# Sixteen-head attention inside a two-layer decoder: operands split once in feature-major form and put together per head by DMAs

## The chip, the cores and the metric

The kernel runs on one core of one Trainium2 chip. The metric is device time in microseconds (us). Before the change three runs gave 2409.03, 2409.72 and 2410.28 us, median 2409.72 us. The trace that is read below comes from a fourth, profiled execution of 2409.15 us, whose span (first to last recorded instruction) is 2407.4 us; the 1.75 us beside it are start and end of the program.

## The reference, cut to what matters

Two decoder layers work on one sequence x of 2048 rows and 256 features. Each layer has a self attention, a cross attention to a context of 1601 rows, and a feed-forward net, each followed by `layernorm(x + ...)`. Two of the six parts are softmax attentions with 16 heads of only 16 features, and these two are what the change is about:

```python
# layer 0, self attention, causal, 4 key/value heads shared by 16 query heads
q, k, v = bitlinear(x, Wq), bitlinear(x, Wk), bitlinear(x, Wv)
q, k = rotary(rms_norm(q)) * q_gain, rotary(rms_norm(k))
scores = where(causal, q @ k.T / sqrt(16), -inf)          # 2048 x 2048 per head
y = softmax(scores) @ v;  out = bitlinear(y, Wp)
# layer 1, cross attention, 16 key/value heads, masked keys
q, k, v = x @ q_w.T + q_b, ctx @ k_w.T + k_b, ctx @ v_w.T + v_b
scores = where(mask, -inf, q @ k.T / sqrt(16))            # 2048 x 1601 per head
out = softmax(scores) @ v
```

I call them attention 0 and attention 1. The other four parts are not changed.

## The kernel before, in words

Every engine has its own instruction stream, written out by hand in program order; engines meet only at counting semaphores. Rings of two PSUM buffers carry most hand-overs: `RA` (one bank each, emptied by ScalarE or VectorE) and `RD`/`RW` (one bank, or two banks side by side, emptied by VectorE).

To keep fp32 accuracy in bf16 matmuls, each query and key number is split into three bf16 parts (high, middle, low), and the six products that matter are stacked along the contraction: 6 x 16 = 96 rows (`SPL`). Row 96 carries the key mask, rows 97 and 98 the negated row maximum of the softmax in two bf16 parts, so the score matmul gives `q.k - max` at once. `QT[b]` and `KT[b]` hold one head in this form, [99 rows x positions].

One head runs through units (c, j): a block of 512 queries and a tile of 128 keys; 40 units per head in attention 0 (the causal half), 52 in attention 1. Per unit TensorE computes the scores (`scores`, L441, four 32-column strips of the array that work side by side), ScalarE takes the exponential (L970), and TensorE multiplies it with the values (`values`, L456, fp32). Between the units stand the steps that prepare the next head (`prep`, by the table `after` of `attention_plan`): steps 0 to 3 transpose the stacked keys and queries of that head on TensorE (L407, L411), VectorE copying the result into `KT`, `QT` (L1282, L1284); then 24 (attention 0) or 32 (attention 1) score blocks for the row maxima, each up to 128 x 1024 (matmuls L419, VectorE's max L1287); then VectorE forms the negated maximum `nm` (L1295 to L1297), TensorE transposes it in two steps (L429) and VectorE copies it into rows 96 to 98 of `QT` (L1290). Score block 0 of the next head waits for that copy. The result of a head comes out feature-major; ScalarE copies it (L974), TensorE transposes it (L467), VectorE divides by the sum of the softmax (L1302, L1303) into `Y`.

The stacks themselves are made ahead of each attention in token-major form: VectorE forms the parts (`split`, L1237 to L1243), ScalarE fills in the repeated slots (`fill_stack`, L952). SyncE (SP) issues only the loads of inputs and the store of the result; inside the attentions it issues nothing.

Of the kernel before, what the change touches and what calls it, by code (L numbers as in the profile page):

```python
# [19 lines left out]
ALU = mybir.AluOpType  # L20
# [23 lines left out]
KPITCH = 100  # L44
# [7 lines left out]
def attention_plan(causal, keys):  # L52
# [13 lines left out]
    n_prep = 4 + len(maxima) + 2  # L66
    n_units = len(units)
    after = [[] for _ in units]
    first = [[c for c, _, _ in units].index(c) for c in range(NC)]
    for m in range(4):  # L70
        after[m].append(("prep", m))
    after[4].append(("before", 1))


    lo_u, hi_u = 5, n_units - 7
    share = np.cumsum([0] + [QC - lo + 64 for _, _, lo in units[lo_u:hi_u]])
    cost = np.cumsum([0] + [w + 64 for _, _, w in maxima])
    for k in range(len(maxima)):
        u = int(np.searchsorted(share, cost[k] * share[-1] / cost[-1], side="right")) - 1
        after[lo_u + u].append(("prep", 4 + k))  # L80
    after[n_units - 4].append(("prep", n_prep - 2))
    after[n_units - 3].append(("prep", n_prep - 1))
    after[first[2] + 4].append(("out", 0))
    last = [4 * c + g if causal else tiles - 1 for c in range(NC) for g in range(4)]
    return dict(causal=causal, keys=keys, tiles=tiles, units=units, maxima=maxima, n_prep=n_prep,
                n_units=n_units, after=after, per_head=n_prep + 2, last=last, first=first,
                items=n_prep * H + 2 * H)
# [5 lines left out]
ACT_ITEMS = [("xiT", 4), ("z", T), ("o0", NC * H), ("yiT", 4), ("xT0", 8), ("kT", 8), ("pT", 4 * T),  # L93
             ("xT1", 8), ("wk", 4), ("xT2", 8), ("wq", 4), ("xT3", 8), ("o1", NC * H),
             ("xqT", 4), ("gam", 4), ("hT", T)]
DVE_ITEMS = [("attn0", A0["items"]), ("yo", T), ("vx", CT + 1), ("qx", 2 * T), ("down", T),
             ("q1", T // 2), ("kv1", CT + 1), ("attn1", A1["items"]), ("ff1", T)]
# [5 lines left out]
KV1 = [(j, (0, 1)) for j in range(CT - 1)] + [(CT - 1, (0,)), (CT - 1, (1,))]  # L103
# [31 lines left out]
def build(nc, a, out):  # L135
    ctx = ExitStack()
    with ctx:
# [22 lines left out]
        bx0 = sb("bx0", [P, 4])  # L160
        rows = sb("rows", [P, 5, D])
# [22 lines left out]
        def attention_buffers(off):  # L184
            bf = lambda o, n: at(off + o, n).bitcast(BF16)
            return dict(
                QT=[bf(0, 1024), bf(1024, 1024)], KT=[bf(2048, 1024), bf(3072, 1024)],
# [170 lines left out]
        def _(pe):  # L358
# [33 lines left out]
            def attention(A, B, ring_d, ring_o, st, pr, aug_ready, kv_of):  # L392
                U, NP, NR = A["n_units"], A["n_prep"], A["per_head"]

                def prep(m, h, b, n, slot):

                    if m == 4:

                        RW.emptied(pe, ring_d, n - 1)
                    if m == NP - 2:  # L400

                        pe.wait_ge(aug_ready, h + 1)
# [1301 lines left out]
```

## Time and profile before

| what | before |
|---|---|
| median of three runs | 2409.72 us |
| the profiled execution / its span | 2409.15 us / 2407.4 us |
| busy: TensorE, VectorE, ScalarE | 2057.1, 1609.8, 1088.1 us (85%, 67%, 45%) |
| chain that ended last, by engine | TensorE 74%, VectorE 20%, ScalarE 2% |
| the same by line | L419 13%, L441 11%, L456 11%, L1287 9% |
| attention 0: preparation / first maxima / 15 head periods / last head | up to 112 / to 146 / to 649 / to 673 us |
| attention 1: the same | 1409 to 1483 / to 1530 / to 2168 / to 2201 us |

The page gives shares of the whole span, and the whole span is many stages with different limits. So the table's last two lines are what to hold on to: two long stretches in which the same head pattern repeats 15 times, each with a preparation ahead of it. A head period is read as the distance between two equal events of neighbouring heads.

### The profile page before, as it was taken

The page shows a single profiled execution, that of the slowest core. Times are in us where ns is not written, and L with a number is a line of the kernel's source. Part 1 is how long each engine was busy: PE and PEld are TensorE (multiplying, and loading weights), DVE is VectorE, ACT ScalarE, POOL GpSimd, SP SyncE. Part 2 cuts the span into 40 slices and gives each one's busy share as a digit, 9 for nine tenths or more (in the row PEclk, how much of TensorE's full clock was granted, in tenths as well). Part 3 has the DMA queues.
Part 4 walks back from the last instruction along what each step waited for, and adds up shares of the span by engine and source line. Part 5 has one row for each costly group of instructions (what it writes and reads, how often), then busy time and mean ns, then how long its engine had stood idle before and what let it go on. Part 6 is the DMA issues. An engine that isn't in the chain of part 4 may idle for free.

```text
span 2407.4 us, 68655 instructions
## 1 busy us (share of the span) xinstructions
PE 2057.1 (85%) x31244; PEld 1310.3 (54%) x31244; DVE 1609.8 (67%) x2255; ACT 1088.1 (45%) x1967; POOL 36.4 (2%) x20
## 2 busy tenths in 40 slices
PE   2189999999959999798999976899999999995596
PEld 1046666666626666455444354455555555552496
DVE  5978777877664555322214466778888788884797
ACT  3336666666722232211000033377777777775233
POOL 0000000000000000000230000000000000000000
PEclk8579999999969999899999997799999999998798
DMA  3000000000010111200000001000000000000000
GB/s 118 0 2 3 3 3 3 3 3 3 3 67 28 59 63 41 79 0 0 0 1 0 1 0 44 2 3 3 3 3 3 3 3 3 3 3 2 1 0 36
DMA packets 6519, 36.14 MB, mean 15 GB/s; under 512 B 2032, under 2 KB 2544, under 8 KB 5360
## 3 DMA queue, kind: packets, MB, share of 16 engines
q1 hardware_dynamic: 6256, 32.09, 3.6%
q8 instruction: 232, 3.80, 0.6%
q14 instruction: 31, 0.25, 0.0%
HBM read 29.99 MB, written 2.10 MB: 13 GB/s over the span
## 4 chain that ended last, share of the span: by engine, by line
PE 74%; DVE 20%; ACT 2%; issue 2%; DVEq 1%; DMA 0%; ACTq 0%; SPq 0%
PE ps L419 13%; PE ps L441 11%; PE ps L456 11%; DVE mxp L1287 9%; PE ps L568 4%; PE ps L590 4%; PE ps L879 4%; PE ps L623 3%; PE ps L762 2%; PE ps L664 2%; PE ps L699 2%; PE ps L673 2%; PE ps L631 2%; PE ps L411 2%; PE ps L407 2%
## 5 line engine op out<-in xcount | busy, mean ns | idle before, releaser
L970 ACT ACTIVATE arena<-ps 128x512 f32<-128x512 f32 x1472 | 802.3, 569 | 444.8 <-PE ps L441 321.7
L1287 DVE TENSOR_REDUCE mxp<-ps 128x1 f32<-128x1024 f32 (+4 forms) x896 | 822.9, 954 | 83.0 <-PE ps L419 37.6
L441 PE MATMUL ps<-arena 99*32 99x512 bf16 (+3 forms) x5888 | 618.0, 369 | 8.3 <-DVE arena L1290 5.1
L456 PE MATMUL ps<-arena 128*32 128x128 f32 x11008 | 609.6, 274 | 0.1
L419 PE MATMUL ps<-arena 97*32 97x512 bf16 (+4 forms) x6656 | 485.0, 352 | 67.4 <-DVE mxp L1287 63.4
L456 PEld LDWEIGHTS ps<-arena 128*32 128x32 f32 x11008 | 327.7, 110 | 148.2 <-issue 7.9
L419 PEld LDWEIGHTS ps<-arena 97*32 97x32 bf16 x6656 | 161.0, 97 | 223.6 <-DVE mxp L1287 155.0
L441 PEld LDWEIGHTS ps<-arena 99*32 99x32 bf16 x5888 | 190.1, 95 | 65.9 <-ACT arena L970 23.8
L407 PE MATMUL ps<-identb,arena 128*99 128x128 bf16 x464 | 41.7, 236 | 76.0 <-DVE t L1272 66.4
L568 PE MATMUL ps<-arena 128*128 128x512 f32 (+1 forms) x256 | 92.1, 512 | 7.7 <-DVE X L1394 5.8
L590 PE MATMUL ps<-arena 128*128 128x256 f32 (+1 forms) x416 | 92.7, 380 | 1.6 <-ACT arena L1027 1.6
L879 PE MATMUL ps<-arena 128*128 128x128 f32 x768 | 91.9, 277 | 0.1
L879 PEld LDWEIGHTS ps<-arena 128*128 128x128 f32 x768 | 88.0, 192 | 0.3 <-ACT arena L1086 0.3
L590 PEld LDWEIGHTS ps<-arena 128*128 128x128 f32 (+1 forms) x416 | 77.8, 190 | 11.8 <-issue 1.9
L623 PE MATMUL ps<-XT,arena 128*128 x192 | 83.2, 593 | 1.0 <-ACT XT L931 1.0
L407 PEld LDWEIGHTS ps<-identb,arena 128*99 128x99 bf16 x464 | 32.3, 135 | 92.9 <-DVE t L1272 66.6
L1282 DVE COPY arena<-ps 99x1024 bf16<-99x1024 bf16 x64 | 41.0, 641 | 61.0 <-PE ps L407 61.0
L1027 ACT ACTIVATE arena<-ps 128x512 f32<-128x512 f32 x64 | 29.5, 512 | 115.4 <-PE ps L579 115.4
L1443 DVE TENSOR_SCALAR arena<-ps 128x512 f32<-128x512 f32 x32 | 22.1, 691 | 83.8 <-PE ps L664 83.8
L952 ACT ACTIVATE arena<-arena 128x2048 bf16<-128x2048 bf16 (+5 forms) x39 | 46.8, 1264 | 65.7 <-DVE arena L1243 65.7
L568 PEld LDWEIGHTS ps<-arena 128*128 128x128 f32 x256 | 45.4, 190 | 56.6 <-issue 54.1
L425 PE MATMUL ps<-causal_qk,identb 128*32 128x128 bf16 x1024 | 74.3, 224 | 0.0
(231 smaller groups left out, 2237.8 us busy)
## 6 DMA issues: line engine op xcount, KB each, us to landing
arena<-in_mask SPq DMA_DIRECT2D x16, 800.5 KB, 4.2
arena<-in_w_lin SPq DMA_DIRECT2D x1, 4096.0 KB, 12.3
arena<-in_w_ff SPq DMA_DIRECT2D x1, 2304.0 KB, 8.3
X<-in_x SPq DMA_DIRECT2D x1, 2048.0 KB, 8.4
out_x<-X SPq DMA_DIRECT2D x1, 2048.0 KB, 6.3
ctxT<-in_ctxT SPq DMA_DIRECT2D x1, 1664.0 KB, 8.8
wx<-in_wx SPq DMA_DIRECT2D x2, 768.0 KB, 10.2
ctxT<-in_w SPq DMA_DIRECT2D x1, 1024.0 KB, 4.8
```

What stands on the lines that cost most here:

```text
L407: last = pe.transpose(o16[0:KROWS, P * (j % 8):P * (j % 8) + P], B["k"][:, j, kv_of(h), 0:KROWS], identb[:, :])
L411: last = pe.transpose(o16[0:SPL, P * j:P * j + P], B["q"][:, 8 * (m - 2) + j, h, :], identb[:, :])
L419: last = pe.matmul(o[G * g:G * g + G, x:y], B["QT"][b][0:SPL + 1, P * t + G * g:P * t + G * g + G], B["KT"][b][0:SPL + 1, a0 + x:a0 + y], ...
L425: last = pe.matmul(o[G * g:G * g + G, w - P:w], identb[:, G * g:G * g + G], causal_qk[:, :], start=False, stop=True)
L441: last = pe.matmul(o[G * g:G * g + G, lo:QC], B["KT"][b][0:KROWS, P * j + G * g:P * j + G * g + G], B["QT"][b][0:KROWS, c * QC + lo:c * QC ...
L456: last = pe.matmul(o[32 * g:32 * g + 32, 0:P], B["V"][b][:, j, :], B["Pr"][u % 4][:, P * g:P * g + P], start=j == 0, stop=j == A["last"][4 ...
L568: last = pe.matmul(SC4[:, 512 * c:512 * c + w], qt0[u][:, k, :], kT0[:, k, 512 * c:512 * c + w], start=k == 0, stop=k == KD - 1)
L590: last = pe.matmul(o[:, 0:D], pT[u][0:w, j, :], v0[0:w, j, :], start=j == 0, stop=j == CT - 1)
L623: last = pe.matmul(o, w[:, k, P * m:P * m + P], XT[:, k, bass.ts(i, 512)], start=k == 0, stop=k == KD - 1)
L879: last = pe.matmul(bank[4 + half][:, P * m - 512 * half:P * m - 512 * half + P], slab[u][:, m, tap:tap + P], tap_diag[:, tap, m, :], start ...
L970: act.activation(B["Pr"][u % 4][:, lo:QC], SU[u % 2][:, lo:QC], ACT.Exp).then_inc(pr, 1)
L1287: last = dve.tensor_reduce(mxp[:, t, a0 // 1024:a0 // 1024 + 1], o[:, 0:w], AX.X, ALU.max)
```

## The change

- The parts are made once, feature-major: for attention 0 they are transposed to `FQ` and `fk_hm`, `fk_l` on TensorE after the split (`operand_transposes`), for attention 1 the projections themselves are computed feature-major (`k1`, `q1`) and split there. ScalarE makes the high and middle parts, VectorE the remainders.
- Per head SP puts `QT` and `KT` together by 12 DMAs from one place in SBUF to another, 16 rows x 2048 (or 1664) bf16 each, into one of three buffers (`NB = 3`) instead of two.
- The negated maxima are turned on VectorE (32 x 32 blocks) and brought into rows 97 and 98 of `QT` by four DMAs per head of 2 x 16 pieces of 32 bf16; SP issues them ahead of the loads of a later head. Row 96 of `KT` keeps the mask.
- The values' matmuls write all four query blocks of a head into one bank with the queries ordered so that VectorE's 32 x 32 transpose gives token-major rows: ScalarE's copies and TensorE's transposes of outputs go, one VectorE transpose per head comes. On the causal diagonal the values' matmuls become narrower.
- The maxima of the next head now spread over the units 0 to `n_units - 10` (before 5 to `n_units - 7`).
- The constant rows are filled by GpSimd (`pads`), before by VectorE.

```diff
@@ attention_plan
-    lo_u, hi_u = 5, n_units - 7
-    share = np.cumsum([0] + [QC - lo + 64 for _, _, lo in units[lo_u:hi_u]])
+    hi_u = n_units - 10
+    share = np.cumsum([0] + [QC - lo + 64 for _, _, lo in units[:hi_u]])
...
@@ SyncE
+            def load_queries(A, h):
+                done = A["ld_op"][h % NB]
+                for n, (row, times) in enumerate(((0, 3), (48, 2), (80, 1))):
+                    src = FQ[n][DH * (h % 8):DH * (h % 8) + DH, h // 8, :]
+                    for i in range(times):
+                        sp_.dma_start(QT[h % NB][row + DH * i:row + DH * i + DH, :], src).then_inc(done, 16)
+            def load_keys(A, h, parts, width):
+                for i, n in enumerate((0, 1, 2, 0, 1, 0)):
+                    sp_.dma_start(KT[h % NB][DH * i:DH * i + DH, 0:width], parts[n]).then_inc(A["ld_op"][h % NB], 16)
+            def load_maxima(A, h):
+                sp_.wait_ge(A["nm"], h + 1)
+                q = QT[h % NB][96:97, :]
+                for b in range(4):
+                    x = nmt[32 * b:32 * b + 32, :]
+                    y = bass.AP(tensor=q.tensor, offset=q.offset + pitch + 32 * b, ap=[[pitch, 2], [128, 16], [1, 32]])
+                    sp_.dma_start(y, x).then_inc(A["ld_nm"][h % NB], 16)
+            def operands(A, keys_of):
+                for h in range(NB):
+                    load_queries(A, h)
+                    keys_of(h)
+                load_maxima(A, 0)
+                for h in range(H):
+                    if h + 1 < H:
+                        load_maxima(A, h + 1)
+                    if h + NB < H:
+                        sp_.wait_ge(A["st"], (h + 1) * A["n_units"])
+                        load_queries(A, h + NB)
+                        keys_of(h + NB)
...
+            sp_.wait_ge(s["pads"], 13)
+            RA.all_emptied(sp_, "qk0")
+            operands(S0, keys0)
...
+            sp_.wait_ge(s["low_done"], 5 + 16)
+            operands(S1, keys1)
@@ TensorE
+                    if u == 0:
+                        pe.wait_ge(A["ld_nm"][h % NB], 16 * 4 * (h // NB + 1))
...
-                    for g in range(lo // P, 4):
-                        last = pe.matmul(o[32 * g:32 * g + 32, 0:P], B["V"][b][:, j, :],
-                                         B["Pr"][u % 4][:, P * g:P * g + P], start=j == 0,
-                                         stop=j == A["last"][4 * c + g])
+                    b0 = lo // P
+                    for g in range(4):
+                        last = pe.matmul(o[G * g:G * g + G, P * c + G * b0:P * c + P], V[h % 2][:, j, :],
+                                         Pr[u % 4].rearrange("p (b g i) -> p b g i", b=4, g=4)[:, b0:4, g, :],
+                                         start=j == 0, stop=u == U - 1 or A["units"][u + 1][0] != c)
...
@@ GpSimd
+                for b in range(NB):
+                    if b == 2 and count:
+                        pool.wait_ge(s["low_done"], 5)
+                    fill(KT[b][96:P, :], 1.0)
+                if count:
+                    for b in range(NB):
+                        fill(KT[b][96:97, :], 0.0)
...
@@ VectorE
+            rotate_block(0)
+            rotate_block(1)
+            take_rest(0)
+            for n in range(2, 5):
+                rotate_block(n)
+                take_low(n - 2)
+                take_rest(n - 1)
+            take_rest(4)
+            take_low(3)
+            take_low(4)
...
-                    elif m < 4:
-                        last = dve.tensor_copy(B["QT"][b][0:SPL, 1024 * (m - 2):1024 * (m - 1)], o16[0:SPL, 0:1024])
...
+                        dve.transpose(nmt, nmh).then_inc(A["nm"], 1)
+                def outputs(h):
+                    o = RA.to_empty(dve, ring_o, h)
+                    ch.wait()
+                    dve.transpose(Ot, o).then_inc(RA.free, 1)
+                    RA.emptied(dve, ring_o, h)
+                    o = Ot.rearrange("p (n d) -> p n d", d=32)
+                    ch.link(dve.reciprocal(recip, o[:, :, DH]))
+                    ch.mark(tt(Y[:, :, h * DH:h * DH + DH], o[:, :, 0:DH],
+                               recip.unsqueeze(2).broadcast_to([P, T, DH]), ALU.mult))
...
```

How the change moves the work is seen on three engines. First VectorE, one head of attention 0 before (`ps` is PSUM, `arena` the large SBUF buffer, `mxp` and `nm` the maxima, `XT` holds `Y`):

```order
L1287 TENSOR_REDUCE mxp<-ps 128x1 [waits dve_full] x11
L1295 TENSOR_REDUCE nm<-mxp 128x16 [waits dve_free]
L1296 CAST arena<-nm 128x16 [waits chain]
L1297 TENSOR_TENSOR arena<-nm,arena 128x16 [waits chain]
L1290 COPY arena<-ps 32x1024 [waits dve_full] x2
L1282 COPY arena<-ps 99x1024 [waits dve_full] x2
L1284 COPY arena<-ps 96x1024 [waits dve_full] x2
L1302 RECIPROCAL rden<-ps 128x8 [waits dve_full]
L1303 TENSOR_TENSOR XT<-ps,rden 128x8x16 [waits chain]
L1287 TENSOR_REDUCE mxp<-ps 128x1 [waits dve_full] x13
L1302 RECIPROCAL rden<-ps 128x8 [waits dve_full]
L1303 TENSOR_TENSOR XT<-ps,rden 128x8x16 [waits chain]
```

The same engine and place in the changed kernel:

```order
L1372 TENSOR_REDUCE mxp<-ps 128x1 [waits dve_full] x18
L1379 TENSOR_REDUCE nm<-mxp 128x16 [waits ld_nm0_1,dve_free]
L1380 CAST arena<-nm 128x16 [waits chain]
L1381 TENSOR_TENSOR arena<-nm,arena 128x16 [waits chain]
L1382 STREAM_TRANSPOSE arena<-arena 128x32 [waits chain]
L1372 TENSOR_REDUCE mxp<-ps 128x1 [waits dve_full] x6
L1387 STREAM_TRANSPOSE arena<-ps 128x512 [waits chain,act_full]
L1390 RECIPROCAL rden<-arena 128x16 [waits act_free]
L1391 TENSOR_TENSOR XT<-arena,rden 128x16x16 [waits chain]
```

Six copies between the two groups of maxima are gone, the outputs of a head come in one piece, and they now stand among the maxima (after the sixth) in full. Next SP, the stretch between attention heads, which before held nothing (the load after `keymask` was that of the feed-forward weights); in the changed kernel one head is:

```order
L347 DMA arena<-arena 2x16x32 [waits nm0]
L347 DMA arena<-arena 2x16x32 x3
L334 DMA arena<-arena 16x2048 [waits st0]
L334 DMA arena<-arena 16x2048 x5
L338 DMA arena<-arena 16x2048 x6
```

Four small DMAs wait for the maxima (`nm0`), twelve larger ones for the end of a head's scores (`st0`). Last TensorE at the seam of two heads of attention 0, before (L429 turns the maxima, L407 begins the next head's keys):

```order
L429 MATMUL ps<-identb,arena 32x128 [waits dve_free]
L429 MATMUL ps<-identb,arena 32x128 x7
L456 MATMUL ps<-arena 32x128 [waits p0]
L456 MATMUL ps<-arena 32x128 x3
L441 MATMUL ps<-arena 32x128 [waits p0]
L441 MATMUL ps<-arena 32x128 x3
L445 MATMUL ps<-causal_kq,identb 32x128 x4
L456 MATMUL ps<-arena 32x128 [waits p0]
L456 MATMUL ps<-arena 32x128 x2
L441 MATMUL ps<-arena 32x512 [waits p0,dve_free]
L441 MATMUL ps<-arena 32x512 x3
L445 MATMUL ps<-causal_kq,identb 32x128 x4
```

and in the changed kernel (L490 scores, L506 values, L469 maxima):

```order
L506 MATMUL ps<-arena 32x96 [waits p0]
L506 MATMUL ps<-arena 32x96 x3
L490 MATMUL ps<-arena 32x512 [waits p0,ld_nm0_2]
L490 MATMUL ps<-arena 32x512 x3
L494 MATMUL ps<-causal_kq,identb 32x128 x4
L506 MATMUL ps<-arena 32x64 [waits p0]
L506 MATMUL ps<-arena 32x64 x3
L490 MATMUL ps<-arena 32x384 [waits p0]
L490 MATMUL ps<-arena 32x384 x3
L494 MATMUL ps<-causal_kq,identb 32x128 x4
L469 MATMUL ps<-arena 32x128 [waits dve_free,ld_op0_0]
```

The transposes are gone, the first scores of a head wait for DMAs (`ld_nm0_2`), and the first maximum of the head after it follows two score groups later.

## Rows read from the trace of the kernel before

**Rows 1.** Windows by stage: us, busy (count) PE PEld DVE ACT POOL, PEclk, DMA.

```profile
146.00:649.40 503.40, 478.84 (x11572) 336.29 (x11564) 401.59 (x553) 318.43 (x674) 0.00 (x0) 1.00 0.01 3
1530.00:2168.50 638.50, 608.85 (x13917) 363.17 (x13917) 536.17 (x673) 459.00 (x853) 0.00 (x0) 0.99 0.01 3
```

**Rows 2.** VectorE in time, attention 0: start us, length us, line, operation, count [idle before].

```profile
299.31 11.32 DVE L1287 TENSOR_REDUCE mxp<-ps 128x1 f32<-128x384 f32 x11
...
311.12 0.23 DVE L1297 TENSOR_TENSOR arena<-nm,arena 128x16 bf16<-128x16 f32 x1
...
320.52 0.62 DVE L1287 TENSOR_REDUCE mxp<-ps 128x1 f32<-128x128 f32 x2 [0.40 <-PE ps L425]
```

**Rows 3.** VectorE in time, attention 1, one head.

```profile
1751.61 20.95 DVE L1287 TENSOR_REDUCE mxp<-ps 128x1 f32<-128x1024 f32 x21 [0.72 <-PE ps L419]
1772.48 0.20 DVE L1302 RECIPROCAL rden<-ps 128x8 f32<-128x8 f32 x1
...
1773.10 10.65 DVE L1287 TENSOR_REDUCE mxp<-ps 128x1 f32<-128x577 f32 x11
...
1794.03 20.94 DVE L1287 TENSOR_REDUCE mxp<-ps 128x1 f32<-128x1024 f32 x21 [0.72 <-PE ps L419]
```

**Rows 4.** Chain in order of time, attention 1: start us, length us, what.

```profile
1787.92 0.58 PE ps L407 x8
...
1789.85 0.22 PE ps L441 x4
...
1793.36 0.64 PE ps L419 x8
```

**Rows 5.** Groups by line: shapes, count, busy us, mean ns, idle before.

```profile
L1443 DVE TENSOR_SCALAR arena<-ps 128x512 f32<-128x512 f32 x32 | 22.1, 691 | 83.8 <-PE ps L664 83.8
L1526 DVE TENSOR_TENSOR arena<-ps,rows 128x256 f32<-128x256 f32 x13 | 5.5, 420 | 10.6 <-PE ps L837 10.6
L931 ACT ACTIVATE arena<-ps 128x1024 bf16<-128x1024 bf16 x8 | 7.8, 1020 | 46.8 <-PE ps L371 46.8
```

**Rows 6.** SP in time: four DMAs in a row.

```profile
986.53 1.81 SPq L338 DMA_DIRECT2D arena<-in_spread  x4
```

**Rows 7.** DMA issues: count, KB each, median us to landing; then landing of L338.

```profile
arena<-in_mask SPq DMA_DIRECT2D x16, 800.5 KB, 4.2
arena<-in_w_ff SPq DMA_DIRECT2D x1, 2304.0 KB, 8.3
DMA to landing us min/median/max: 12.7/12.8/13.0
```

**Rows 8.** ScalarE in time, last head of attention 1.

```profile
2187.92 5.49 ACT L970 ACTIVATE arena<-ps 128x512 f32<-128x512 f32 x10 [0.33 <-PE ps L441]
```

**Rows 9.** VectorE in time, preparation of attention 0.

```profile
62.57 1.22 DVE L1252 TENSOR_TENSOR arena<-arena 128x1024 f32<-128x1024 f32 x1
...
67.68 0.69 DVE L1237 CAST arena<-arena 128x1024 bf16<-128x1024 f32 x1
...
70.40 1.23 DVE L1243 TENSOR_TENSOR arena<-arena 128x1024 f32<-128x1024 f32 x1
...
107.98 1.76 DVE L1270 MEMSET arena<- 32x2048 bf16 x1 [0.48 <-issue]
...
116.85 0.62 DVE L1287 TENSOR_REDUCE mxp<-ps 128x1 f32<-128x128 f32 x2 [0.41 <-PE ps L425]
```

**Rows 10.** VectorE in time, preparation of attention 1.

```profile
1417.33 0.27 DVE L1503 MEMSET arena<- 128x256 uint32 x1
...
1489.04 1.89 DVE L1287 TENSOR_REDUCE mxp<-ps 128x1 f32<-128x1024 f32 x2 [1.15 <-PE ps L419]
```

**Rows 11.** Chain in order of time: fp32 matmuls of 512 columns.

```profile
1263.88 13.73 PE ps L699 x32
```

**Rows 12.** TensorE in time; then three windows as in rows 1.

```profile
757.73 2.84 PE L568 MATMUL ps<-arena 128*128 128x512 f32 x6 [1.92 <-DVE arena L1384]
...
755.00:785.00 30.00, 27.58 (x127) 19.56 (x127) 20.32 (x18) 10.12 (x15) 0.00 (x0) 1.00 0.24 82
...
1413.00:1421.00 8.00, 7.71 (x32) 4.90 (x31) 7.55 (x23) 4.17 (x8) 0.00 (x0) 0.61 0.00 0
...
1488.00:1527.00 39.00, 24.36 (x256) 6.56 (x256) 30.59 (x34) 0.00 (x0) 0.00 (x0) 0.50 0.00 1
```

More of the change, by code:

```diff
@@ L43 @@
 KROWS = SPL + 3
-KPITCH = 100
+NB = 3
 QC = 512
@@ L65, in attention_plan @@
             maxima.append((t, a, min(1024, end - a)))
-    n_prep = 4 + len(maxima) + 2
-    n_units = len(units)
+    n_units, n_max = len(units), len(maxima)
     after = [[] for _ in units]
[L69 to L72, printed above, removed]
-    lo_u, hi_u = 5, n_units - 7
-    share = np.cumsum([0] + [QC - lo + 64 for _, _, lo in units[lo_u:hi_u]])
-    cost = np.cumsum([0] + [w + 64 for _, _, w in maxima])
@@ L78, in attention_plan @@
[L78 to L87, printed above, removed]
+    hi_u = n_units - 10
@@ new lines, in attention_plan @@
+    share = np.cumsum([0] + [QC - lo + 64 for _, _, lo in units[:hi_u]])
+    cost = np.cumsum([0] + [w + 64 for _, _, w in maxima])
+    for m in range(n_max):
+        after[int(np.searchsorted(share, cost[m] * share[-1] / cost[-1], side="right")) - 1].append(m)
+    last = [4 * c + b if causal else tiles - 1 for c in range(NC) for b in range(4)]
+    return dict(causal=causal, keys=keys, tiles=tiles, units=units, maxima=maxima, n_max=n_max, n_units=n_units,
+                after=after, last=last, items=n_max * H)
@@ L212, in build @@
[L212 to L220 removed]
+        bf = lambda o, n: at(o, n).bitcast(BF16)
@@ L462, in outputs @@
[L462 to L475 removed]
+                    o = RA.banks[h % 2] if u else RA.to_fill(pe, ring_o, h)
@@ L1328, in attention @@
+                for m in range(M):
+                    maxima(m, 0)
+                for h in range(H):
+                    for u in range(U):
+                        if h < H - 1:
+                            for m in A["after"][u]:
+                                maxima(m, h + 1)
+                        if u == 4 and h:
+                            outputs(h - 1)
+                outputs(H - 1)
+                ch.wait()
                 RW.all_emptied(dve, ring_d)
-            attention(A0, b0, "attn0", s["aug0"])
+            attention(S0, "attn0", "o0")
@@ L1540, in _ @@
+            split_blocks(8)
+            for n, (j, x0, x1) in enumerate(VX):
+                o = RD.to_empty(dve, "v1", n)
+                tt(v_1[:, j, x0:x1], o[:, x0:x1], rows[:, 4, x0:x1], ALU.add).then_inc(RD.free, 1)
+            attention(S1, "attn1", "o1")
             with dve.Fori(0, T // 4) as i:
```

616 lines of the change are left out of this document (308 added, 308 removed).

## The prediction, made before the changed kernel had run

> **What bounds the kernel now.** I read first the windows by stage, then VectorE in time inside one head, then the chain there. The windows [rows 1] show two stretches of 503 and 638 us in which TensorE is busy 95% of the time at the full granted clock and VectorE 80 and 84%; ScalarE is at 63 and 72% and does not bind. Inside a head the picture splits. While the maxima run in attention 1, VectorE has no idle time: 21 maxima in 20.95 us, 11 more in 10.65 us [rows 3]. Between the last maximum of one head (1783.75) and the first of the next (1794.03) VectorE has 10.3 us with no maximum in them; attention 0 has the same seam, 310.63 to 320.52, 9.9 us [rows 2]. So a head period is a maxima stretch, bound by VectorE, plus a seam, bound by the chain nm, transposes, copies, next head's transposes. Attention 0: 23.7 + 9.9 = 33.55 us; attention 1: 32.1 + 10.3 = 42.42 us. Each counts 15 times.
>
> **The maxima stretch.** What goes: one of two output pieces (0.20 us reciprocal [rows 3] and about 0.3 us multiply): -0.5. What comes: one transpose of 128x512 from PSUM, which no row shows; the nearest is another VectorE pass over the same shape, 0.69 [rows 5]; a reciprocal of 16 columns, 0.25 with its hand-over; a multiply over 256 columns, 0.42 [rows 5]; hand-overs 0.1: +1.45. If the transpose ran at a quarter of that pass it would be 0.2, at half speed 1.4; I take 0.69. Net +0.9 per head, on the path, since VectorE is the bound there. In attention 0 VectorE waits for TensorE here and there; there the narrower values' matmuls and the pause of VectorE at the outputs give back about 0.3 (between 0 and 2). New stretches: 24.3 and 33.1 us. What hides the narrower matmuls' main gain is VectorE itself.
>
> **The seam.** Gone from TensorE: the 8-transpose groups of 0.58 us, such as [rows 4], four per head, the turned maxima and the outputs' transposes, with the six copies and the waits between them. What is late next is the path nm, DMA, score block 0. From the last maximum the three nm operations take 0.72 (310.63 to the end of [rows 2]'s middle row). Then the DMA path, D: a 128x32 transpose on VectorE, 0.2; SP's start, 0.05; four issues, where four DMAs of SP in a row took 1.81, so the fourth starts 1.36 after the first [rows 6]; its landing. Two loads that ran alone give the landing: 800.5 KB in 4.2 and 2304 KB in 8.3 us [rows 7], so 2.73 us per MB and 2.0 us that do not depend on size; plus 0.3 for small pieces. D = 3.9 us. No row shows a copy inside SBUF or pieces of 64 bytes, so I bound it: 2.25 from below (one landing, issues free), 13 from above (128 KB pieces that landed after 12.8 us behind a 4 MB load [rows 7]); I take 3.9 because it rests on the loads that ran alone. Nothing else is queued on SP then: the twelve loads of the head three later come behind, cost about 5.4 us of issue, and have a whole head to land. After landing, TensorE still does score block 0, one values group, score block 1 (0.22 each [rows 4]) and the first block of maxima (0.64 to VectorE's start): 1.3; in attention 0 the first blocks are narrow, 0.9. New seams: 0.72 + 3.9 + 0.9 = 5.5 and 0.72 + 3.9 + 1.3 = 5.9 us.
>
> Does anything end later than that? In the seam ScalarE has ten units: ten exponentials took 5.49 us, 0.54 each [rows 8]. TensorE fills the last maximum about 1.7 us before VectorE ends it in attention 1 (2.0 in attention 0), so by this path score block 0 could start 0.9 us before the DMA path lets it in attention 1, 2.3 us before in attention 0 (its last units are narrow). The DMA path ends last in both.
>
> Periods: 24.3 + 5.5 = 29.8 (-3.75) and 33.1 + 5.9 = 39.0 (-3.4). Over 15 heads each: -56 and -51 us.
>
> **The preparations.** Attention 0: at 62.6 us VectorE starts its rotations, 5.1 us each up to the first cast [rows 9]; five of them and ten subtractions of 1.23 [rows 9] make 38 us. But the last two blocks now wait in a ring: ScalarE makes two casts and three copies per block (1.02 each [rows 5]), and VectorE's last subtractions need casts that stand behind those copies in ScalarE's order; I count 11 us of such waits. VectorE ends at 111 us, where before it ended at 107.5. Then GpSimd fills four rows that wait for this end, one after the other; no row shows GpSimd filling, VectorE took 1.76 us for the same shape plus 0.38 between two [rows 9]: 8.6 us (between 2 and 17). Only then SP issues twelve loads (5.4) and the last lands 2.1 later: first maxima at 127.4, before 116.4 (the last of [rows 9], less 0.45 of TensorE). +11, and +1 for the first D against the transposes it replaces.
>
> Attention 1: VectorE is done with the layer norm at 1417.3 and the first maximum came at 1489.0 [rows 10]. Now TensorE's fp32 projections set the pace: 16 matmuls of 512 columns took 13.73 us [rows 11], two per block 1.72. Keys, six blocks left: 8.8 (two are narrow); transposes of x 8; queries, eight blocks, 14; values 12; hand-overs 2.5: first maximum at about 1463.5. The loads of the first head are covered by the values' projection. -25, +1 for D.
>
> Last heads: the chunk copies on ScalarE and two of the waits go, the transposed output comes at the end: -1 each. Elsewhere nothing moves on the path: the masks and feed-forward weights are issued some 16 us later but are needed 80 us after attention 0.
>
> **Sum.** -56 - 51 + 12 - 24 - 2 = -121 us on the profiled execution's 2409.15, which lies 0.6 below the median: 2288 us.
>
> **Rivals.**
>
> Four landings in a row. If the four DMAs of a head do not overlap, D is 0.25 + 4 x 2.0 = 8.25, 4.35 more in each of 30 seams: +130, so 2418, slower than before. It decides from D = 7.9 on. For it: no row shows such small pieces. Against it: the four DMAs of 128 KB were issued over 1.8 us and landed within 0.3 us of the same delay each [rows 6, 7], so they ran side by side. The Trainium skill, DMA: Bandwidth & Descriptors, section Rules for kernel authors, says to join many small transfers into a large one, since below 64 KB one pays mostly overhead; that speaks against this change, whose four pieces per head hold 2 KB each. By that page's fixed cost of about 2.0 us, paid four times, the sum would be the same 2418; by the rows it is paid once, behind the issues, and the sum is 2288.
>
> A quick DMA path. With D at 2.25 the seam in attention 0 shortens by 1.65; in attention 1 only by 0.9, as the exponentials then end last: -25 and -13, so 2250. For it: a copy inside the chip may land sooner than the loads that I fitted.
>
> The clock falls in the seam. TensorE would idle about 2.3 us per seam in attention 0 and 1 us in attention 1. After an idle of 1.92 us the window stood at full clock; after the idle ahead of the layer-1 transposes it stood at 0.61, and while the first maxima ran alone it stayed at the lower level for 39 us [rows 12]. If each seam costs what that longer idle did (0.61 over 8 us is 6 us at the lower level), up to 3 us are lost per head: +47 for attention 0 alone, +94 for both, 2335 to 2382. The Trainium skill, TensorE: Matmul & The Clock Gate, section HAM oscillation, describes just this: bursts of matmuls between DMA waits each start cold. By that rule the sum is 2335 to 2382; by the row with 1.92 us it is 2288.
>
> The values' moving operand is read slower. It now comes in runs of 32 numbers. If that doubled a values group (+0.22 us), TensorE, which has about 0.14 us to spare in two maxima of attention 1, would bind: over 92 units x 16 heads up to +324, less the spare, near 2490. No row shows such a read; nothing in the strips that already run side by side speaks for it.
>
> **How the numbers follow.** Forecast 0.50, quick path 0.20, clock 0.15, landings in a row 0.08, slow operand 0.04, the rest 0.03. About 0.2% is what the three runs can tell from no change. Faster: the first three and a little of the rest, 0.87; same 0.02; slower 0.11. The range runs from the quick path, with GpSimd at its quick end and attention 1's first maxima at the full clock (2238), to D = 6 with the slow end of the preparation (2288 + 63 + 9 = 2360) and, a little beyond, most of the clock's case (2370).
>
> **What would show it.** In the changed profile: VectorE idle 5 to 6 us between the last and the first maximum; score block 0 released by a DMA and not by ScalarE (else the quick path); the four small DMAs landing 3.7 us after the first issue; the granted clock 1.00 through the seams; the transpose of 128x512 near 0.7 us; a first maximum near 127 us in attention 0, and about 46 us between layer norm and first maximum in attention 1. It is wrong if periods are not near 29.8 and 39.0, above all if D is not between 3 and 5.

## The result, and the profile after

| | before | changed |
|---|---|---|
| median | 2410.00 us (4 runs, 2409.03 to 2410.43) | 2295.58 us (4 runs, 2295.32 to 2296.23) |
| ratio, 95% interval | | 0.9524 [0.9513, 0.9536] |
| profiled execution / span | 2409.15 / 2407.4 us | 2295.32 / 2293.5 us |

The change gains 114 us; 121 were forecast, 2288 us for 2295.58. A sum that close can hide errors of both signs, and here it does. The table cuts both profiled executions at the same events: the first maximum of each attention, the operation that negates a head's maxima (32 times; 15 periods lie between the first and the last of an attention), the last output. The +1 us that the forecast sets for the first DMA path of each attention falls into that attention's first period, so it is counted with the periods: -56 + 1 and -51 + 1.

| stage | before, us | after, us | change | forecast |
|---|---|---|---|---|
| start to first maximum, attention 0 | 116.85 | 126.12 | +9.3 | +11 |
| first head's maxima alone | 25.37 | 25.76 | +0.4 | 0 |
| 15 periods, attention 0 | 504.02 | 448.10 | -55.9 | -55 |
| last head | 27.27 | 27.81 | +0.5 | -1 |
| middle stage | 736.6 | 735.8 | -0.8 | 0 |
| layer norm to first maximum, attention 1 | 78.9 | 66.8 | **-12.2** | **-25** |
| first head's maxima alone | 37.55 | 36.71 | -0.8 | 0 |
| 15 periods, attention 1 | 638.94 | 581.03 | **-57.9** | **-50** |
| last head | 35.32 | 35.70 | +0.4 | -1 |
| final stage | 206.6 | 209.8 | +3.2 | 0 |

The sum is -113.8, the difference of the two profiled executions. The preparation of attention 1 lost 13 us against the forecast, its periods gained 8 more.

The two long stretches, as in [rows 1] (us, then busy time and count of TensorE, its loads, VectorE, ScalarE, GpSimd, then TensorE's clock and the DMA share):

```profile
151.88:599.98 448.10, 396.03 (x11404) 249.85 (x11404) 340.70 (x463) 300.38 (x607) 0.00 (x0) 0.99 0.16 27
1467.02:2048.05 581.03, 534.96 (x13098) 318.49 (x13100) 481.70 (x582) 439.16 (x787) 0.00 (x0) 0.99 0.11 19
```

In attention 0 VectorE's busy time fell by 61 us (401.59 in [rows 1] to 340.70; the cuts differ a little), and the stretch by 56; in attention 1 by 54 and 58. Most of what is left of its idle time sits in the seam: in attention 0 4.8 of 7.2 us per period. VectorE in time, attention 0, the answer to [rows 2]:

```profile
570.13 0.19 DVE L1379 TENSOR_REDUCE nm<-mxp 128x16 f32<-128x32 f32 x1
...
570.77 0.21 DVE L1382 STREAM_TRANSPOSE arena<-arena 128x32 bf16<-128x32 bf16 x1
575.75 0.62 DVE L1372 TENSOR_REDUCE mxp<-ps 128x1 f32<-128x128 f32 x2 [4.77 <-PE ps L475]
...
579.71 0.70 DVE L1387 STREAM_TRANSPOSE arena<-ps 128x512 f32<-128x512 f32 x1
580.45 0.26 DVE L1390 RECIPROCAL rden<-arena 128x16 f32<-128x16 f32 x1
580.74 0.42 DVE L1391 TENSOR_TENSOR XT<-arena,rden 128x256 f32<-128x256 f32 x1
581.08 3.54 DVE L1372 TENSOR_REDUCE mxp<-ps 128x1 f32<-128x896 f32 x4
```

The seam went from 9.9 to 5.65 us. The output stands in the middle of the next head's maxima and takes 1.37 us there (579.71 to 581.08); the transpose of 128x512, which had no row before, took 0.70. In attention 1 the seam is 6.0 us (5.93 in the head shown):

```profile
1505.47 0.19 DVE L1379 TENSOR_REDUCE nm<-mxp 128x16 f32<-128x32 f32 x1
...
1511.37 1.89 DVE L1372 TENSOR_REDUCE mxp<-ps 128x1 f32<-128x1024 f32 x2 [5.04 <-PE ps L469]
```

What the seam is made of, from the chain in order of time, attention 0 (start, length, what):

```profile
570.77 0.22 DVE arena L1382
570.99 0.02 issue
571.01 0.66 SPq L347
571.66 0.04 issue
571.71 0.66 SPq L347
572.36 0.04 issue
572.40 0.60 SPq L347
573.00 0.04 issue
573.04 1.70 DMA arena<-arena
574.75 0.04 issue
574.79 0.40 PE ps L490 x4
```

The DMA path D, from the end of the three maxima operations to the landing, is 570.77 to 574.75: 3.98 us, and 3.9 was forecast. Its parts are not as forecast. SP starts one DMA every 0.68 us here, where the loads of [rows 6] started every 0.45, so the fourth starts 2.03 us after the first and not 1.36; and it has landed 1.70 us after its own start, not 2.3.

### The profile page after: what moved, and what is told of

It is laid out like the page before. It is cut to its first block, busy times and chain, and to the rows that moved or that the text cites. A ratio compares the mean times of both kernels' runs of the same rounds, so it can differ in the third digit from the quotient of the medians.

```text
span 2293.5 us, 67209 instructions
## 1 busy us (share of the span) xinstructions
PE 1907.5 (83%) x30476; PEld 1171.3 (51%) x30476; DVE 1462.0 (64%) x2013; ACT 1052.5 (46%) x1856; POOL 66.1 (3%) x43
## 4 chain that ended last, share of the span: by engine, by line
PE 60%; DVE 25%; ACT 6%; issue 3%; DMA 2%; SPq 2%; DVEq 1%; POOL 0%; ACTq 0%
DVE mxp L1372 14%; PE ps L469 11%; PE ps L490 7%; PE ps L506 6%; ACT arena L1000 4%; PE ps L603 4%; PE ps L625 4%; PE ps L921 4%; PE ps L658 4%; PE ps L797 2%; PE ps L734 2%; PE ps L699 2%; PE ps L708 2%; PE ps L666 2%; SPq L347 2%
## 5 line engine op out<-in xcount | busy, mean ns | idle before, releaser
L490 PE MATMUL ps<-arena 99*32 99x512 bf16 (+3 forms) x5888 | 556.8, 369 | 37.0 <-DMA arena<-arena 27.0
L506 PE MATMUL ps<-arena 128*32 128x128 f32 (+3 forms) x11776 | 555.8, 265 | 0.1
L469 PE MATMUL ps<-arena 97*32 97x512 bf16 (+4 forms) x6656 | 462.0, 352 | 99.4 <-DVE mxp L1372 84.7
L506 PEld LDWEIGHTS ps<-arena 128*32 128x32 f32 x11776 | 314.5, 110 | 168.8 <-ACT arena L1000 0.8
L469 PEld LDWEIGHTS ps<-arena 97*32 97x32 bf16 x6656 | 149.9, 97 | 246.9 <-DVE mxp L1372 174.3
L490 PEld LDWEIGHTS ps<-arena 99*32 99x32 bf16 x5888 | 153.2, 94 | 120.4 <-ACT arena L1000 49.2
L1461 DVE SCALAR_TENSOR_TENSOR arena<-arena,ps 128x1601 f32<-128x1601 int32 x16 | 29.2, 1824 | 57.5 <-PE ps L603 57.5
L1502 DVE SCALAR_TENSOR_TENSOR arena<-ps,arena 128x512 f32<-128x512 f32 x24 | 16.6, 692 | 75.9 <-ACT arena L1077 75.9
L434 PE MATMUL ps<-identb,arena 128*128 128x128 bf16 x96 | 11.1, 304 | 62.0 <-DVE arena L1274 61.2
L475 PE MATMUL ps<-causal_qk,identb 128*32 128x128 bf16 x1024 | 60.0, 227 | 0.0
```

Of the source, the lines that this page charges most:

```text
L469: last = pe.matmul(o[G * g:G * g + G, x:y], QT[h % NB][0:SPL + 1, P * t + G * g:P * t + G * g + G], KT[h % NB][0:SPL + 1, a0 + x:a0 + y], ...
L475: last = pe.matmul(o[G * g:G * g + G, w - P:w], identb[:, G * g:G * g + G], causal_qk[:, :], start=False, stop=True)
L490: last = pe.matmul(o[G * g:G * g + G, lo:QC], KT[h % NB][0:KROWS, P * j + G * g:P * j + G * g + G], QT[h % NB][0:KROWS, c * QC + lo:c * QC ...
L506: last = pe.matmul(o[G * g:G * g + G, P * c + G * b0:P * c + P], V[h % 2][:, j, :], Pr[u % 4].rearrange("p (b g i) -> p b g i", b=4, g=4)[ ...
```

## Experiments

All changes are to the changed kernel, 2295.58 us. The kernel before, timed beside each of them, stood at 2409.96 to 2410.09 us. The cuts below show the main lines of an edit; `...` stands for lines left out.

**Left out: the four DMAs.**

```diff
 def load_maxima(A, h):
-    sp_.wait_ge(A["nm"], h + 1)
+    return
...
-    pe.wait_ge(A["ld_nm"][h % NB], 16 * 4 * (h // NB + 1))
...
-    dve.wait_ge(A["ld_nm"][(h - 1) % NB], 16 * 4 * ((h - 1) // NB + 1))
```

> The four DMAs that put the turned maxima into the queries' operand are left out with the waits on them, so the maxima are not subtracted from the scores; all else stays. Theory (the DMA path ends last in every seam, and ScalarE's path close behind it): in attention 0 ScalarE had been idle for 1.2 us when the released scores came, in attention 1 TensorE for 0.35 us; 15 times 1.3 and 15 times 0.35 are 25, so about 2270. The prediction's own margins, 2.3 and 0.9 us, would give 48, so 2247. Rival (the DMA is not what releases a seam): the total stays at 2295.

2265.65 us, -30. The periods fall from 29.86 to 28.97 us and from 38.75 to 38.34; the first period of each attention falls by 5 us (30.32 to 25.20 and 38.45 to 33.10). VectorE in attention 0:

```profile
293.68 0.21 DVE L1382 STREAM_TRANSPOSE arena<-arena 128x32 bf16<-128x32 bf16 x1
297.77 0.62 DVE L1372 TENSOR_REDUCE mxp<-ps 128x1 f32<-128x128 f32 x2 [3.88 <-PE ps L475]
```

With the whole path gone VectorE still idles for 3.88 us of 4.77. So behind the first head the DMAs do end last, but only by 0.9 and 0.4 us: right behind them stands the tail of a head on TensorE and ScalarE. The prediction had 2.3 and 0.9 for these margins, so its quick DMA path, 2250, could not have been reached by any speed of the DMAs.

**More and smaller DMAs.** Eight issues of 1 KB per head, then six (two of the four cut in two).

```diff
     for b in range(4):
-        x = nmt[32 * b:32 * b + 32, :]
+        for r in range(2):
+            x = nmt[32 * b + 16 * r:32 * b + 16 * r + 16, :]
...
```

> Each of the four DMAs of a head's maxima is cut in two, 8 issues of 1 KB in place of 4 of 2 KB. Theory (what a seam pays per DMA is its issue on SP, 0.66 us, and the landings lie side by side): four more issues, 2.65 us in each of 32 seams, +85, so about 2380. Rival 1 (landings in a row, 1.7 us each): +6.8 us per seam, +218, so about 2510. Rival 2 (issues run ahead and cost nothing, as with the 0.45 us of the loads at the start counted once): +0 to +10.

2449.60 us, +154, between the theory's 2380 and the rival's 2510. SP in time and three windows behind one seam of attention 0 (columns as above):

```profile
289.87 5.85 SPq L349 DMA_DIRECT2D arena<-arena  x8
```
```profile
290.00:298.00 8.00, 3.87 (x120) 2.30 (x116) 0.00 (x0) 3.30 (x8) 0.00 (x0) 0.94 0.12 18
298.00:302.00 4.00, 3.93 (x116) 2.57 (x110) 2.79 (x5) 1.99 (x6) 0.00 (x0) 0.69 0.60 104
302.00:310.00 8.00, 6.30 (x196) 4.07 (x188) 7.15 (x10) 4.45 (x10) 0.00 (x0) 1.00 0.21 36
```

Four more issues took 3.2 us more (5.85 for 2.65; seven of the eight took 0.5 to 0.6 us each, one 1.49), but a period grew by 4.55 us in attention 0 and 4.80 in attention 1. The other 1.4 to 1.6 us come with the granted clock, 0.69 for the 4 us behind the seam. Whether that is a price per DMA or the clock's, six issues were to tell:

> Two of the four DMAs of a head's maxima are cut in two, six issues in place of four, on the changed kernel. Eight issues made a period 4.55 us longer in attention 0 and 4.80 in attention 1, where the issues themselves took 3.15 more; behind those seams the granted clock stood at 0.69 and 0.76 for 4 and 7 us. Theory (the rest is the clock, which falls only when TensorE's pause in the seam gets long enough): two issues cost 1.5 us per seam in 32 seams, +47, and the clock falls in few or no seams, so about 2343 and in any case under 2355. Rival 1 (the rest is a cost per DMA, such as a longer landing, in proportion to the DMAs): half of eight's 154, +77, so about 2373. Rival 2 (the clock falls as it does with eight): +47 and 1.5 per seam, about 2390.

2379.35 us, +84: by its total next to rival 1. The single periods say otherwise. In attention 0 six of the 15 are 31.0 to 31.2 us, all others 32.0 to 34.5; there is no common surcharge. One of each kind, the whole period and 4 us behind its seam:

```profile
379.65:414.12 34.47, 29.14 (x776) 18.09 (x768) 22.95 (x32) 20.46 (x42) 0.00 (x0) 0.90 0.15 26
386.00:390.00 4.00, 3.45 (x76) 2.18 (x80) 1.27 (x3) 1.54 (x4) 0.00 (x0) 0.50 0.55 91
414.12:445.13 31.01, 26.54 (x776) 16.77 (x768) 22.77 (x31) 20.26 (x41) 0.00 (x0) 1.00 0.17 29
420.00:424.00 4.00, 3.77 (x148) 2.74 (x152) 2.63 (x6) 2.60 (x7) 0.00 (x0) 1.00 0.63 105
```

and TensorE's first scores in both:

```profile
386.47 0.62 PE L493 MATMUL ps<-arena 99*32 99x512 bf16 x4 [3.04 <-DMA arena<-arena]
419.95 0.40 PE L493 MATMUL ps<-arena 99*32 99x512 bf16 x4 [2.05 <-DMA arena<-arena]
```

Where the clock stays at 1.00 (2.4 GHz), the period is 1.16 us longer than 29.86, which is what the two more issues take on SP (3.83 for 2.65). Where TensorE had idled 3.04 us, it came back at 0.50, the 1.2 GHz level, and the period was 3.5 us longer still: 1.0 of that because the six issues took 4.83 in this seam, the other 2.5 behind it. So 38 of the 84 us are the two issues (1.18 x 32), and most of the rest lies in the periods in whose seams the clock fell; a part of it is single issues of up to 1.76 us there. The theory was right that the rest comes with the clock and wrong that this would be rare: behind the first seam of each attention the clock fell in 17 of 28 seams, in the changed kernel in none. Nor does the length of the pause alone decide, as the theory had it. First scores in two seams of attention 1:

```profile
1843.04 0.62 PE L493 MATMUL ps<-arena 99*32 99x512 bf16 x4 [1.63 <-DMA arena<-arena]
1884.16 0.40 PE L493 MATMUL ps<-arena 99*32 99x512 bf16 x4 [1.62 <-DMA arena<-arena]
```

The pauses are equal, and yet the granted clock stood at 0.59 from 1843 to 1847 and at 1.00 from 1884 to 1888. With eight issues one pause of 2.85 us was followed by 1.00. What makes the clock fall in one seam and not in the other was not shown.

**Outputs in the seam.** TensorE does the last values groups ahead of the next head's first scores; VectorE's output moves from unit 4 of the next head to the seam.

```diff
-                        if u == 4 and h:
-                            outputs(h - 1)
+                    outputs(h)
...
```

> TensorE does the last two values groups of a head ahead of the next head's first scores, and VectorE turns and normalises the head's output in the seam, not in the middle of the next head's maxima. Theory (VectorE bounds the maxima stretch, and the 1.37 us of the output are on the path there): in the seam VectorE is idle for 4.8 us, the output takes 1.4 of them; less 0.3 to 0.5 us, by which the first scores are later behind the last exponential in attention 1, each period is about 1.0 us shorter: -28, so about 2267. Rival 1 (in attention 0 TensorE is the one that is late in the stretch, so what VectorE is given back becomes waits): attention 1 alone gains, -15, so about 2280. Rival 2 (the last values group holds the first scores up, and that costs as much as the output did): 0 or slower.

2271.21 us, -24. Both attentions gain, so rival 1 falls: periods 28.70 (-1.16) and 38.15 (-0.60). VectorE:

```profile
269.13 0.21 DVE L1380 STREAM_TRANSPOSE arena<-arena 128x32 bf16<-128x32 bf16 x1
272.83 0.72 DVE L1385 STREAM_TRANSPOSE arena<-ps 128x512 f32<-128x512 f32 x1 [3.48 <-PE ps L506]
...
274.21 0.61 DVE L1370 TENSOR_REDUCE mxp<-ps 128x1 f32<-128x128 f32 x2
```

The stretch of maxima lost 1.26 us in attention 0 and 1.18 in attention 1, but the seam grew, by 0.10 and 0.58. So most of the 1.37 us is hidden in attention 0 and less than half in attention 1, where the last values group, now ahead of the first scores, waits for ScalarE's exponential (0.18 us at 1572.18). VectorE's stretch was the bound, and the output was on it.

**Full-width values.**

```diff
-                    b0 = lo // P
+                    b0 = 0
```

> The values' matmuls on the diagonal blocks of attention 0 read all 512 columns again and not only those that the mask leaves; the columns in front hold what an earlier unit left there, so the sums of those rows are not the reference's. Twelve units of a head are longer by 0.06 to 0.17 us, 1.3 us per head on TensorE. Theory (VectorE bounds the stretch with maxima and the DMA path the seam, so most of this is hidden): at most 0.3 us per head, total within 5 us of 2295.6. Rival (in attention 0 TensorE is late often enough in the stretch that each such group is on the path): +1.3 us in 16 heads, about 2316.

The columns read in addition are stale, so this kernel's sums are not the reference's; it serves for its time alone. 2303.39 us, +8. Attention 0's period grows to 30.45, by 0.58 of the 1.3 us; attention 1, whose units are all full, keeps 38.75. Neither side: about half is hidden. So TensorE binds for part of attention 0's stretch, and the narrowing gave about 9 us there (0.58 x 15), where the forecast had 0.3 per head.

**GpSimd's fills behind the layer norm.** In the changed kernel VectorE's layer norm ahead of attention 1 takes 15.7 us, before 7.2 (to the end of the 16 normalisations). First the row of before, then of after, VectorE and GpSimd:

```profile
1412.07 5.26 DVE L1348 TENSOR_SCALAR X<-X,mean,rstd  x16 [0.36 <-DVE rstd L1344]
```
```profile
1362.80 12.76 POOL L1193 MEMSET arena<- 128x512 f32 x10 [152.81 <-DVE X L1573]
...
1364.47 1.70 DVE L1419 TENSOR_SCALAR var<-t 128x16 f32<-128x16 f32 x1
...
1367.07 12.20 DVE L1425 TENSOR_SCALAR X<-X,mean,rstd  x16 [0.36 <-DVE rstd L1421]
```

The same work, 7 us longer, and an operation on 16 columns 1.70 instead of 0.17, beside ten fills on another engine. Only five of the 16 normalisations start while a fill runs: the first takes 1.08 us, the four behind it 1.97 each, beside fills of 32x2048 that take 1.83 to 1.84. The eleven behind the last fill take 0.40 each, as before.

```diff
-            pool.wait_ge(s["add_done"], T // 2)
+            pool.wait_ge(s["normed"], 4 * T)
             pads(13, False)
```

> The ten GpSimd fills of attention 1 wait for the end of the layer norm instead of running beside it. In the changed kernel they begin at 1362.80 and take 12.76 us, and beside them the 16 normalisations on VectorE take 12.20 us where they took 5.26 before, and a 16-column operation 1.70 where it took 0.17: 8.5 us. Theory (the two engines hold each other up): the layer norm is back at about 7.2 us and the total falls by 8, to about 2287. Rival 1 (the layer norm is slow for another reason, such as what lies where in the memory): the normalisations stay at 12.2 and the total at 2295.5. Rival 2 (the hold-up only moves on to the key blocks behind the layer norm, whose subtractions also read and write the memory that GpSimd fills): the layer norm is quick, those operations grow, and the total falls by 2 to 5.

2288.18 us, -7.4. The theory holds, and rival 2 does not:

```profile
1366.12 5.26 DVE L1425 TENSOR_SCALAR X<-X,mean,rstd  x16 [0.36 <-DVE rstd L1421]
...
1371.44 12.63 POOL L1193 MEMSET arena<- 128x512 f32 x10 [160.86 <-DVE X L1425]
...
1373.57 0.69 DVE L1602 TENSOR_TENSOR arena<-arena 128x512 bf16<-128x512 f32 x1
```

The normalisations are back at 5.26, and the subtractions that now run beside the fills keep their 0.69. The Trainium skill, SBUF — State Buffer, section SBUF: two separate sides, describes this: VectorE and GpSimd share one pair of ports, which one of them holds for a whole instruction; an operation of VectorE in a 2-port mode meets every GpSimd operation there, one with two SBUF inputs only a GpSimd operation that reads. The trace agrees on both sides: a fill reads nothing, and of VectorE's operations the one-input fp32 normalisation was held up and the two-input subtraction was not. That the normalisation ran in a 2-port mode no row shows.

**Preparation of attention 0.** Four buffers for the split queries, and two fills less ahead of the first loads.

```diff
-                if n >= 3:
-                    RA.emptied(act, "qk0", 4 + 3 * (n - 3) + 2)
...
-            sp_.wait_ge(s["pads"], 13)
+            sp_.wait_ge(s["pads"], 11)
...
+                    if h == 2:
+                        sp_.wait_ge(s["pads"], 13)
...
```

> Preparation of attention 0 only: the split queries get four buffers in place of two, so that ScalarE's casts no longer wait for copies of the block two before, and GpSimd fills the rows of the first two operand buffers before it waits for VectorE, so that the loads of heads 0 and 1 wait for two fills less. Theory (the waits in the ring, 5.09 and 5.28 us on VectorE, and the fills are on the path): VectorE ends about 9 us earlier, the first loads are issued behind ScalarE's last copy rather than behind the fills, 3 us earlier again; first maximum at about 115 and not 126.1, total about 2285. Rival (ScalarE's copies, 1.02 us each, set the end whatever the buffers): only the fills' 3 us, total about 2292.

2292.23 us, -3.4: the fills' part alone. VectorE's two waits are where they were in the changed kernel (5.09 and 5.28 us):

```profile
100.15 1.22 DVE L1318 TENSOR_TENSOR arena<-arena,XT 128x1024 f32<-128x1024 f32 x1 [5.09 <-ACT XT L1020]
...
107.79 1.23 DVE L1323 TENSOR_TENSOR XT<-arena,XT 128x1024 bf16<-128x1024 f32 x1 [5.28 <-ACT XT L1024]
```

My theory of the ring was wrong: the casts wait because in ScalarE's order three copies stand ahead of them. That was tested in the last run below.

**Maxima all the way round.** If VectorE idles in the seam because TensorE's order gives it nothing to do, the first maxima of the head after next can stand there; their operands have landed a head earlier. TensorE's first scores of the next head then stand behind these maxima and a values group.

```diff
-    hi_u = n_units - 10
-    share = np.cumsum([0] + [QC - lo + 64 for _, _, lo in units[:hi_u]])
+    turned = list(range(hi_u, n_units)) + list(range(hi_u))
+    share = np.cumsum([0] + [QC - units[u][2] + 64 for u in turned])
...
+        (early if u >= hi_u else after)[u].append(m)
...
+                        if h < H - 2:
+                            for m in A["early"][u]:
+                                maxima(m, h + 2)
...
```

> The maxima of a head are spread over all units of a round instead of all but the last ten: the first of them are done in the last ten units of the head two before, ahead of the first scores that wait for the four DMAs. Nothing else is changed. Theory (the seam is paid because VectorE has no maxima in it, not because the DMAs are slow): VectorE is left with its stretch and the 0.85 us of the turned maxima, 33.7 us in attention 1 and at most 25 in attention 0; TensorE is then nearly as late (its busy time is 26.5 and 35.7 us per period, tails of the pipeline counted), so periods of about 26 and 35 us, -3.8 and -3.7 each, and a total near 2182. Rival 1 (the DMA path is still last, since the tail behind the last maximum is no longer in work than the path): periods lose 1 to 2 us, total 2235 to 2265. Rival 2 (the maxima in the tail hold up the scores there, each waiting for VectorE, and ScalarE starves): no gain or slower, 2295 and up.

2230.23 us, -65; periods 28.35 and 35.68 (26 and 35 expected, so the total is 48 us above the theory's 2182). The seam is gone:

```profile
264.04 0.21 DVE L1391 STREAM_TRANSPOSE arena<-arena 128x32 bf16<-128x32 bf16 x1
264.18 0.58 DVE L1381 TENSOR_REDUCE mxp<-ps 128x1 f32<-128x128 f32 x2
```

So the DMA path matters only through what stands in order behind it; it can be hidden whole. What is left of the hoped-for gain, from the groups by line (busy, mean ns, then idle before and its releasers):

```profile
L472 PE MATMUL ps<-arena 97*32 97x512 bf16 (+4 forms) x6656 | 465.2, 354 | 77.2 <-DVE mxp L1381 62.4 <-DMA arena<-arena 13.7 <-DVE arena L1631 0.4
L1381 DVE TENSOR_REDUCE mxp<-ps 128x1 f32<-128x1024 f32 (+4 forms) x896 | 827.8, 953 | 154.7 <-PE ps L478 67.9 <-PE ps L472 63.8
```

TensorE waits for VectorE and VectorE for TensorE, in turn, over two buffers; neither is busy throughout. How far a better spacing would remedy this was not tried. Four units more behind the last maximum:

> As in the run above, but the last maximum of a head stands 14 units before the end of the head, not 10, so that the four DMAs have four units more, about 2 us, before the first scores wait for them. Theory (the DMA path is hidden with ten units already): the same time within 5 us. Rival (with ten units it still ends last): up to 30 us less.

2232.71 us, the same within 5 us: attention 0 slower (28.50), attention 1 quicker (35.52). The path was hidden with ten units.

**Together.** The rounds, the fills behind the layer norm and the edits to the preparation:

> All together: maxima spread over the whole round with the last one ten units before the end, the fills of attention 1 behind the layer norm, four buffers and earlier fills in the preparation of attention 0. Theory (the parts lie in different stretches and add up): -113, -7.5 and -10 on 2295.6, so about 2165. Rival (the rounds' gain is less, see its own run): the sum of what the single runs show, within 5 us; more than 5 us away would mean that they share a cause.

2217.02 us, -78.6: the single gains 65.4, 7.4 and 3.4 add up to 76. Then ScalarE's copies one block later, and 14 units in attention 1 alone:

```diff
-            for g in range(4):
-                cast_middle(g + 1)
+            for g in range(5):
+                if g < 4:
+                    cast_middle(g + 1)
                 if g < 3:
                     cast_high(g + 2)
-                for n in range(3):
-                    take_operands(4 + 3 * g + n)
+                for n in range(3 if g else 4):
+                    take_operands(1 + 3 * g + n if g else n)
```

> As the run best, with two things more: in the preparation of attention 0 ScalarE takes each block's copies one block later, so that the casts that VectorE waits for no longer stand behind them; and in attention 1 alone the last maximum stands 14 units before a head's end. Theory (the two waits of 5.09 and 5.28 us on VectorE come from ScalarE's order and not from the number of buffers, since four buffers left them as they were): VectorE's split ends at about 98 and not 108, ScalarE's last copies then follow it by some 6 us, so the first maximum comes 6 to 8 us earlier; with 35.5 in place of 35.7 us in 15 rounds, -3, the total is about 2207. Rival (ScalarE has too much to do there, and its copies end at 113 whatever the order): -3 only, 2214.

2207.39 us, ratio to the kernel before 0.9164 [0.9149, 0.9179], 88 us below the changed kernel. The two waits shrink, and the first maximum comes at 117.0, within 0.2 us of the kernel before [rows 9]:

```profile
96.96 1.23 DVE L1326 TENSOR_TENSOR arena<-arena,XT 128x1024 f32<-128x1024 f32 x1 [2.07 <-ACT XT L1029]
...
100.96 1.22 DVE L1331 TENSOR_TENSOR XT<-arena,XT 128x1024 bf16<-128x1024 f32 x1 [1.64 <-ACT XT L1033]
...
117.00 0.74 DVE L1381 TENSOR_REDUCE mxp<-ps 128x1 f32<-128x128 f32 x2 [14.81 <-PE ps L482]
```

So ScalarE's order made 6.7 of the 10.4 us of these waits. The chain that ended last, of the changed kernel and then of this one:

```profile
PE 60%; DVE 25%; ACT 6%; issue 3%; DMA 2%; SPq 2%; DVEq 1%; POOL 0%; ACTq 0%
```
```profile
PE 75%; DVE 16%; ACT 5%; issue 3%; DVEq 1%; DMA 1%; SPq 0%; ACTq 0%
```

SP and the DMAs have left the chain, and TensorE is the bound of most of it.

## Why the prediction came out as it did, step by step

- **What bounds the kernel, stretch plus seam: held.** The new stretches are 24.2 and 32.7 us (forecast 24.3, 33.1), the seams 5.65 and 6.0 (5.5, 5.9).
- **The output on VectorE: +0.75 per head in attention 1 for +0.9.** 1.37 us come, and what goes is 0.62 [rows 3, from 1772.48 to 1773.10], not 0.5. The moved output shows that it was on the path.
- **The narrower values: under-sized.** 0.58 us per head in attention 0, not 0.3.
- **D: right as a sum, wrong in both its terms.** The issue was 2.03 for 1.36, the landing 1.70 for 2.3; the errors cancelled. The choice of the rows that had been measured alone was good for the landing, and no row of a load told what an issue from SBUF to SBUF would take.
- **What ends next behind D: mis-sized.** 0.9 and 0.4 us, not 2.3 and 0.9. In attention 0 the error lay in letting the first scores start as soon as TensorE had filled the last maximum and the narrow units behind it; ScalarE's exponentials of these units end later.
- **The periods of attention 1: 8 us better.** I took 42.42 for all 15; the first of before was 45.13, and fell by 6.68; the others fell by 3.67 and not 3.4. The +1 set for the first DMA path did not show.
- **Preparation 0: +9.3 for +11**, with three terms off: VectorE's end 108.8 for 111, the fills 7.4 us for 8.6, the twelve issues 7.5 us for 5.4. The waits in ScalarE's order, 10.4 us, were as forecast (11).
- **Preparation 1: the step that failed**, -12.2 for -25. I took VectorE's end of the layer norm over from before [rows 10] and set nothing for GpSimd's fills, as if another engine's work could not touch it: 8.5 us. The rest is in the key blocks, whose six remaining took TensorE 13.4 us and not 8.8; behind 12.41 us of idling for the layer norm the granted clock stood at 0.67:

```profile
1380.43 1.22 PE L864 MATMUL ps<-ctxT,wx 128*128 128x512 f32 x1 [12.41 <-DVE arena L1596]
```
```profile
1379.27:1395.00 15.73, 13.49 (x32) 6.53 (x32) 7.95 (x16) 6.45 (x13) 0.00 (x0) 0.67 0.01 2
```

  That the clock alone explains these blocks was not shown. With the fills moved TensorE idled 4.26 us there and the six blocks took 11.0 us, but 1.35 of the 2.4 us so won went again in the transposes of x behind them (8.28 us for 6.93, with the granted clock at 0.69 from 1388 to 1392), and the first maximum still came 50.4 us behind the layer norm (51.0 in the changed kernel, 46 forecast). What holds this stretch above the forecast stays in part open.
- **The last heads and the final stage:** +0.4 to +0.5 each for -1, and +3.2 for 0. Of the latter 1.9 lie where two groups of transposes are followed by eight fp32 matmuls of 512 columns (9.9 us for 8.0, the eight 5.67 for 3.77), at a granted clock of 0.57 where it was 0.78; not pursued.
- **Rivals.** Landings in a row: no, 1.70 us are paid once; but each further DMA costs 0.6 to 0.8 us of issue. The Trainium skill, DMA: Bandwidth & Descriptors, section Rules for kernel authors, says to join many small transfers into one. Six and eight DMAs in place of four, 84 and 154 us slower, agree with it; what they show to be paid per DMA is the issue. The clock in the seam: behind the first seam of each attention TensorE idles 0.9 us in attention 0, at most 0.53 in attention 1, and the clock stays at 1.00; six and eight DMAs show that this rival was near, and real. The slow operand: a values group runs at 272 ns per matmul, 274 before.

## What to carry to other kernels

Cut the profile before and after at the same events and compare stage by stage; a total that agrees proves little. When work moves to an idle engine or to DMAs, ask three things of it: what it does to its neighbour on the same memory ports, how long its issues take one after another, and which engine's written order stands behind its landing. A wait on a transfer in an in-order stream is best met by placing work there whose operands have long been present: that was worth more (65 us) than the whole price of the transfer (30 us).

## What was not expected of the hardware

- Beside GpSimd fills of 1.80 to 1.84 us an fp32 normalisation on VectorE took 1.97 instead of 0.40 us, and a 16-column operation 1.70 instead of 0.17; a two-input subtraction kept its 0.69.
- An issue of a DMA from SBUF to SBUF took SP 0.60 to 0.75 us with 2 KB and mostly 0.50 to 0.59 with 1 KB, single ones up to 1.89, against 0.45 for loads in a row [rows 6].
- After 2.05 us of idling in a seam TensorE went on at a granted clock of 1.00, after 3.04 at 0.50; the period with the lower clock was 3.5 us longer, 1.0 of it by longer issues. Yet two pauses of 1.62 and 1.63 us were followed by 1.00 and 0.59: the pause alone does not tell which comes.
